# TensorE's second product of B ahead of delta, transposes and projection tiles, in a fused Mamba and ternary FFN layer on eight cores

## What was changed

In TensorE's list of a step, the second product of B for slot k+1 moves from behind the r projection tile to directly behind the down and output pieces, ahead of the delta, transpose, x and r tiles. The first product, the sums for psY, and the down and output pieces stay ahead of it. What each half computes, and the semaphores it waits for, stay the same.

The diff also writes the tables of steps in another form: functions that gave the tile of a step (at_x, at_r, at_down, at_out, ...) become dictionaries (x_at, r_at, acc_at, ...), with the same steps. By the code read side by side, every tile keeps its step, and the order on the other engines stays as it was. Cut to TensorE's list:

```diff
                 if 0 <= k + 1 < NSLOT:
                     b_product(k + 1, 0)
...
-                if at_down(k) is not None:
...
-                if at_out(k) is not None:
...
+                for kind, key, part in acc_at.get(k, []):
...
+                    mm.then_inc(pe_tile if part == 3 else pe_wf, 1)
+                if 0 <= k + 1 < NSLOT:
+                    b_product(k + 1, 1)
                 if at_dt(k) is not None:
                     D = at_dt(k)
...
                     mm.then_inc(pe_tile, 1)
-                if at_x(k) is not None:
-                    c, q = at_x(k)
+                if k in x_at:
+                    c, q = x_at[k]
                     ps = bank(("x", (c, q)))
...
-                if at_r(k) is not None:
-                    c, q = at_r(k)
+                if k in r_at:
+                    c, q = r_at[k]
                     ps = bank(("r", (c, q)))
...
                     mm.then_inc(pe_tile, 1)
-                if 0 <= k + 1 < NSLOT:
-                    b_product(k + 1, 1)
                 for w2, d in ((0, 5), (1, 7)):
```

More of the change, by code:

```diff
@@ L110, in build_program @@
     NSLOT = 64 * NSC
-    FS, FL = 113, 52
-    K0, K1 = -68, max(NSLOT + 64, FS + FL * NSC + 24)
+    FS = 113
+    K0, K1 = -68, NSLOT + 64
     STEPS = range(K0, K1)
     LAG = 4
+    XO = [-26 + 4 * q for q in range(16)]
+    RO = [-24 + 4 * q for q in range(16)]
+    SO = [-17 + 8 * b for b in range(8)]
+    GS = [113 + 52 * g for g in range(NSC)]
+    GO = [4 * f for f in range(8)]
+    TO = [35 + i for i in range(8)]
+    DO = [41 + i for i in range(16)]
+    OO = [15 + 4 * (i // 4) + i % 4 // 2 for i in range(16)]
+    OL = [5 + 4 * (i // 4) + i % 4 // 2 for i in range(16)]
+    LO = (1, 26)
     AHEAD = 2
@@ L184, in nextc @@
         return c if 0 <= c < NSC else None
[L186 to L218, removed]
+    x_at = {-44 + q: (0, q) for q in range(16)}
+    r_at = {-10 + q: (0, q) for q in range(16)}
+    us_at = {-41 + 2 * b: (0, b) for b in range(8)}
+    rs_at = {-7 + 2 * b: (0, b) for b in range(8)}
+    for q in range(16):
+        x_at[6 + 2 * q] = r_at[7 + 2 * q] = (1, q)
+    for c in range(2, NSC):
+        for q in range(16):
+            x_at[64 * (c - 1) + XO[q]] = (c, q)
+            r_at[64 * (c - 1) + RO[q]] = (c, q)
+    for b in range(8):
+        us_at[11 + 4 * b] = rs_at[11 + 4 * b] = (1, b)
+        for c in range(2, NSC):
+            us_at[64 * (c - 1) + SO[b]] = rs_at[64 * (c - 1) + SO[b]] = (c, b)
     def at_chunk(k, s):
@@ L249, in at_ln, with starts_group @@
         c, s = k // 64 + 2, k % 64
[L250 to L271, removed]
+        return 2 * c + LO.index(s) if 2 <= c < NSC and s in LO else None
+    gu_at, gt_at, acc_at = {}, {}, {}
+    for g in range(NSC):
+        for f in range(8):
+            for i in range(4):
+                gu_at[GS[g] + GO[f] + i] = (g, f, i // 2, i % 2)
+        for i in range(8):
+            gt_at[GS[g] + TO[i]] = (g, i)
+        for i in range(16):
+            acc_at.setdefault(GS[g] + DO[i], []).append(("dn", (g, i // 8, i // 4 % 2), i % 4))
+            o = OO[i] if g + 1 < NSC else OL[i]
+            acc_at.setdefault(64 * (g + 1) + o, []).append(("out", (g, i // 8, i // 4 % 2), i % 4))
+    assert max(acc_at) + 4 < K1
+    def starts_group(k):
+        return gu_at[k][0] if k in gu_at and gu_at[k][1:] == (0, 0, 0) else None
     A0, Q0 = 2, 71
@@ L336, in build_program @@
     for k in STEPS:
-        if at_down(k) is not None:
[L338 to L344, removed]
+        for kind, key, part in acc_at.get(k, []):
+            if part == 0:
+                rot = hold((kind, key))
+            wp_no[kind, key + (part,)] = len(wp_free)
+            if part == 3:
+                end((kind, key))
+                wp_free.append(("tile", tile_no[kind, key] + 1))
             else:
@@ L364, in build_program @@
             rot = place(("tr", at_tr(k)))
-        if at_x(k) is not None:
-            rot = place(("x", at_x(k)))
-            if at_x(k)[0] >= 1:
-                wp_no["x", at_x(k)] = len(wp_free)
+        if k in x_at:
+            rot = place(("x", x_at[k]))
+            if x_at[k][0] >= 1:
+                wp_no["x", x_at[k]] = len(wp_free)
                 wp_free.append(None)
-        if at_r(k) is not None:
-            rot = place(("r", at_r(k)))
-            if at_r(k)[0] >= 1:
-                wp_free[wp_no["x", at_r(k)]] = ("tile", tile_no["r", at_r(k)] + 1)
+        if k in r_at:
+            rot = place(("r", r_at[k]))
+            if r_at[k][0] >= 1:
+                wp_free[wp_no["x", r_at[k]]] = ("tile", tile_no["r", r_at[k]] + 1)
         if at_ln(k, 5) is not None:
@@ L385, in build_program @@
             rot = place(("ws", 2))
[L386 to L389, removed]
+        if k in gt_at:
+            rot = place(("gt", gt_at[k]))
+        if k in gu_at:
+            g, f, col, m = gu_at[k]
             rot = place(("gu", (g, f, col, m)))
@@ L404, in build_program @@
     for k in STEPS:
[L405 to L408, removed]
+        for kind, key, part in acc_at.get(k, []):
+            if part == 0:
+                start_at[kind, key] = k
+            if part == 3:
+                end_at[kind, key] = k
     f_no, s_no = {}, {}
@@ L534, in _ @@
                 w = k + AHEAD
[L535 to L549, removed]
+                for kind, key, part in acc_at.get(w, []):
+                    c, f, m = key
+                    if kind == "dn":
+                        if (c, f, m, part) == (0, 0, 0, 0):
+                            for b in range(4):
+                                sp.wait_ge(wq_out[b], 16 * 24)
+                        wload(("dn", (c, f, m, part)), s_w8.ap()[2, f * 4 + part])
+                    else:
+                        if (c, f, m, part) == (0, 0, 0, 0):
+                            sp.wait_ge(wo_out[0], 16 * 16)
+                            sp.wait_ge(wo_out[1], 16 * 16)
+                        wload(("out", (c, f, m, part)), s_wout.ap()[f, part])
+                if w in x_at and x_at[w][0] >= 1:
+                    c, q = x_at[w]
                     if (c, q) == (1, 0):
@@ L553, in _ @@
                     wload(("x", (c, q)), s_win.ap()[q])
-                if at_gu(w) is not None and at_gu(w)[3] == 0:
-                    g, f, col, _ = at_gu(w)
+                if w in gu_at and gu_at[w][3] == 0:
+                    g, f, col, _ = gu_at[w]
                     if g == 0:
@@ L565, in _ @@
                     sp.dma_start(xt[i % 2][:], xh.ap()[2 + i * 128:2 + (i + 1) * 128, :]).then_inc(xt_in[i % 2], 16)
-                if at_ffn(k + 8) is not None and at_ffn(k + 8)[1] == 0:
-                    g = at_ffn(k + 8)[0]
+                if starts_group(k + 8) is not None:
+                    g = starts_group(k + 8)
                     sp.wait_ge(xqs_out, 16 * (g + 1))
@@ L605, in _ @@
                     sp.dma_start(s_xq.ap()[i // 2], xqs[:]).then_inc(xqs_out, 16)
-                for kind, at, last in (("dn", at_down(k - 2), 3), ("out", at_out(k - 2), 1)):
-                    if at is None or at[3] != last:
+                for kind, key, part in acc_at.get(k - 2, []):
+                    if part != 3:
                         continue
[L609 to L612, removed]
+                    c, f, m = key
+                    sp.wait_ge(*evicted((kind, key)))
+                    if (kind, key) in f_no:
+                        u = f_no[kind, key]
                         sp.dma_start(s_mm.ap()[c * CH + m * 128:c * CH + (m + 1) * 128, f * 512:(f + 1) * 512],
@@ L699, in b_product @@
                 mm.then_inc(pe_dbu, 1)
+            acc_bank = {}
             t.wait_ge(const_in, 16 * 6)
@@ L720, in _ @@
                     mm.then_inc(pe_sum, 1)
[L721 to L743, removed]
+                for kind, key, part in acc_at.get(k, []):
+                    c, f, m = key
+                    if part == 0:
+                        acc_bank[kind] = bank((kind, key))
+                        if kind == "dn":
+                            t.wait_ge(*evicted(("gt", (c, 4 * m + 3))))
+                            t.wait_ge(*evicted(("gt", (c, 4 * m + 2))))
+                            t.wait_ge(*evicted(("gt", (c, 4 * m + 1))))
+                            t.wait_ge(*evicted(("gt", (c, 4 * m))))
+                        else:
+                            t.wait_ge(ve_gate, 16 * (c + 1))
+                    w = weight((kind, key + (part,)))
+                    if kind == "dn":
+                        for kb in range(8 * part, 8 * part + 8):
+                            mm = t.matmul(acc_bank[kind][:], guT[:, m * INNER + kb * 128:m * INNER + (kb + 1) * 128],
+                                          w.bitcast(FP8)[:, kb % 8 * 512:(kb % 8 + 1) * 512],
+                                          start=(kb == 0), stop=(kb == 31))
+                    else:
+                        for kq in range(4 * part, 4 * part + 4):
@@ L831, in _ @@
```

(61 more changed lines are left out.)

17 lines of the change are left out of this document (6 added, 11 removed).

## The computation

```python
def _L0_attn_ref(x, W_in, b_in, conv_w, conv_b, W_x, W_dt, b_dt, A_log, W_out, b_out):
    xr = x @ W_in.T + b_in                         # 1024 -> 2 * 2048
    xc, res = jnp.split(xr, 2, axis=-1)
    # causal depthwise convolution of xc with 3 taps gives h
    u = jax.nn.silu(h + conv_b)
    dlt, Bm, Cm = jnp.split(u @ W_x.T, [64, 80], axis=-1)
    delta = jax.nn.softplus(dlt @ W_dt.T + b_dt)
    dA = jnp.exp(jnp.einsum('bld,dn->bldn', delta, -jnp.exp(A_log)))   # n = 16 states
    dBu = jnp.einsum('bld,bln,bld->bldn', delta, Bm, u)
    # chunks of 256 tokens, zero start: carry = dA * carry + dBu; y = sum_n carry * C
    y = y * jax.nn.silu(res)
    return y @ W_out.T + b_out

def _L0_ffn_ref(x, w_gate, w_up, w_down):          # 1024 -> 4096 -> 1024
    # _bitlinear: activations to 8 bits by row maximum, weights to {-1, 0, 1} by mean
    gate = jax.nn.silu(_bitlinear(x, w_gate))
    up = _bitlinear(x, w_up)
    return _bitlinear(gate * up, w_down)

xn = _layernorm(x, axis=-1)
x = x + _L0_attn_ref(xn, ...) + _L0_ffn_ref(xn, ...)
```

## Where the time went without the edit

| | |
|---|---|
| time, median of 3 runs | 2362.16 us (2361.88 to 2362.82) |
| the profiled execution | 2363.51 us |
| its span, slowest core (core 4) | 2362.0 us |
| spans of the 8 cores | 2341.6 to 2362.0 us |
| granted TensorE clock, mean of core 4 | 0.890 |
| TensorE matmul busy | 1778.1 us (75%) |
| VectorE busy | 1783.1 us (75%) |
| ScalarE busy | 1798.9 us (76%) |
| GpSimd busy | 1471.8 us (62%) |
| chain that ended last | PE 28%, ACT 23%, issue 15%, DVE 13%, DMA 12% |
| VectorE scans idle before, for psDB | 88.7 us |
| TensorE products of B idle before, for a scan | 239.1 us |

### One profiled run, no edit

How to read it: one execution, slowest core, us unless ns; L and a number is a source line. 1 busy time by engine, 2 the same in 40 slices (tenths; PEclk the granted TensorE clock), 3 DMA queues, 4 the chain that set the end, 5 groups by cost and what they waited for, 6 DMA issues and landing times.

```text
span 2362.0 us, 46097 instructions; the slowest of 8 cores (2341.6 to 2362.0 us)
## 1 busy us (share of the span) xinstructions
PE 1778.1 (75%) x11276; PEld 1079.4 (46%) x11276; DVE 1783.1 (75%) x2151; ACT 1798.9 (76%) x3382; POOL 1471.8 (62%) x868
## 2 busy tenths in 40 slices
PE   4356655554567789967897898789888989979977
PEld 2234433332434455544454455445455545545442
DVE  5379999755667777985797779777877987986970
ACT  4499978877989777984797669767876977976850
POOL 2146567678877665774467556755575766786670
PEclk9577777777788999999998999899999999999998
DMA  9969999697896675318532584364645365338427
GB/s 283 277 203 297 279 283 294 193 310 250 262 273 215 222 248 181 132 64 266 198 126 90 180 282 138 108 185 151 222 129 189 113 228 184 130 103 272 143 67 273
DMA packets 160469, 474.93 MB, mean 201 GB/s; under 512 B 20485, under 2 KB 37141, under 8 KB 160154
## 3 DMA queue, kind: packets, MB, share of 16 engines
q1 hardware_dynamic: 160218, 471.99, 62.8%
HBM read 425.70 MB, written 46.22 MB: 200 GB/s over the span
## 4 chain that ended last, share of the span: by engine, by line
PE 28%; ACT 23%; issue 15%; DVE 13%; DMA 12%; POOL 4%; SPq 3%; DVEq 1%; ACTq 1%; POOLq 0%
ACT dAb L885 11%; DVE hbuf L1050 8%; PE psD L846 6%; PE psD L732 5%; DMA s_w<-guT 5%; PE psY L718 3%; PE psDB L695 3%; PE psD L775 3%; PE psD L783 3%; PE psD L745 3%; ACT guT L1027 2%; ACT L885 2%; POOL hCall L1321 2%; DMA s_mm<-xrel 2%; ACT L914 1%
## 5 line engine op out<-in xcount | busy, mean ns | idle before, releaser
L1321 POOL TENSOR_TENSOR hCall<-hbuf,Cball 128x1024 bf16<-128x1024 bf16 x512 | 1086.7, 2126 | 599.3 <-DVE hbuf L1050 588.4
L1050 DVE TENSOR_TENSOR_SCAN hbuf<-dAb,psDB 128x512 bf16<-128x512 bf16 x1024 | 1202.6, 1206 | 134.6 <-PE psDB L695 88.7
L885 ACT ACTIVATE dAb<-delta_t,alneg 128x255 bf16<-128x255 bf16 x2048 | 857.4, 494 | 2.5 <-DVE hbuf L1050 0.6
L695 PE MATMUL psDB<-diagall,duT 128*128 128x256 bf16 x2048 | 407.7, 291 | 253.4 <-DVE hbuf L1050 239.1
L846 PE MATMUL psD<-wring,xqf 128*128 128x512 fp8e4 x2048 | 500.1, 388 | 40.6 <-ACT gsb L931 19.4
L695 PEld LDWEIGHTS psDB<-diagall,duT 128*128 128x128 bf16 x2048 | 191.0, 102 | 406.5 <-issue 318.9
L718 PE MATMUL psY<-hCall,eye 128*128 128x256 bf16 x2048 | 339.2, 292 | 13.1 <-DVE gated L1224 13.1
L846 PEld LDWEIGHTS psD<-wring,xqf 128*128 128x128 bf16 x2048 | 198.1, 100 | 255.3 <-issue 76.8
L732 PE MATMUL psD<-wring,guT 128*128 128x512 fp8e4 x1024 | 250.2, 389 | 35.0 <-DMA wring<-s_w 22.9
L718 PEld LDWEIGHTS psY<-hCall,eye 128*128 128x128 bf16 x2048 | 210.5, 104 | 58.3 <-issue 18.4
L775 PE MATMUL psD<-xnsc,wring 128*128 128x258 bf16 x1024 | 155.8, 302 | 81.3 <-DVE delta_t L1104 37.6
(11 more groups left out here) (131 smaller groups left out, 1943.1 us busy)
## 6 DMA issues: line engine op xcount, KB each, us to landing
wring<-s_w SPq DMA_DIRECT2D x256, 512.0 KB, 6.0
wring<-s_wout SPq DMA_DIRECT2D x128, 512.0 KB, 6.8
wring<-s_win SPq DMA_DIRECT2D x112, 512.0 KB, 7.1
gu<-w_ffn SPq DMA_DIRECT2D x104, 512.0 KB, 8.9
guT<-w_ffn SPq DMA_DIRECT2D x88, 512.0 KB, 7.5
s_w<-guT SPq DMA_DIRECT2D x96, 128.0 KB, 6.0
gu<-w_inh SPq DMA_DIRECT2D x17, 512.0 KB, 15.3
xt<-xh SPq DMA_DIRECT2D x16, 512.0 KB, 8.1
```

Of the source, the lines that this page charges most:

```text
L695: mm = t.matmul(psDB[(2 * n + h) % 3][:].rearrange("p (n t) -> p n t", n=2)[:, :, tb * 128:(tb + 1) * 128], duT[Q // 2 % RT][:, (Q % 2 * 2 ...
L885: s.activation(dAb[n % RDA][:, i * CH + 1:(i + 1) * CH], delta_t[Q // 2 % RD][:, Q % 2 * CH + 1:(Q % 2 + 1) * CH], AF.Exp, bias=0.0, scale ...
L1050: v.tensor_tensor_scan(hbuf[k % RH][:, h * 512:(h + 1) * 512], dAb[k % RDA][:, h * 512:(h + 1) * 512], psDB[(2 * k + h) % 3][:], 0.0, ALU. ...
L1321: g_.tensor_tensor(hC[k % RHC][:], hbuf[k % RH][:], Cbc[u % RUN][:], ALU.mult).then_inc(po_mul, 1)
```

## Measured

Run time went up by 1.2%.

| | before | changed |
|---|---|---|
| time, median | 2362.49 us (4 runs, 2361.88 to 2411.05) | 2390.17 us (4 runs, 2385.83 to 2398.98) |
| ratio | | 1.0123, interval 1.0085 to 1.0160 |
| measured again on another chip | 2369.0 us (mean of 21) | 2385.2 us (mean of 3), ratio 1.0081, interval 1.0052 to 1.0110 |
| median span of cores 0 to 3, profiled execution | 2348.4 us | 2375.8 us |

The change makes the kernel slower, by about 1%, where 9 us less was forecast (range 2330 to 2373 us).

A forecast was written before the change was run, and what follows sets the result against it. No single engine was taken to bound the main loop: TensorE, VectorE and ScalarE each 75 to 76% busy, TensorE's program order mattering. Terms -7 - 8 + 6 = -9 us gave 2353 us, range 2330 to 2373.

The forecast's parts named there:

- A product fills the hole ahead of an x tile that waits for its bank: -7 us: Where a projection tile's bank waits for VectorE's delta eviction, B's second product fills TensorE's hole: 7 of at most 14 us.
- VectorE waits less for products of B: -8 us: After 700 us, VectorE's 78.9 us of waits for B products shrink by 30 us; 8 us reach the end.
- Projection tiles slip behind the product's wait, mostly into slack: +6 us: Where VectorE is behind, projection tiles stand behind a wait, delaying ScalarE's conv and gate evictions, mostly in slack: 6 us.
- a way to the other side: TensorE's 75.2 us of scan waits mostly move ahead of projection tiles; 20 us or more back, 2375 us; slower 0.23.
- TensorE's clock: Rival from the follow-up experiments, no chance given: more waits ahead of projection tiles keep TensorE at its lower clock longer.
- Late delta tiles: Follow-up explanation for steps without an x tile, no chance given: delta tiles behind the product make their +4.5 us.

## Looking back

### Why the prediction was wrong

The forecast was 2353 us, 9 us faster; the kernel took 2390.17 us, ratio 1.0123, and on a second chip 1.0081. The main cause: the second product of B now stands ahead of the x projection tile, and the x tile is wanted sooner than the product. With the product moved in the steps with an x tile alone the mean span of the cores grew by 14.7 +-2.2 us, and with it moved in all other steps alone by 4.5 +-2.5 us; the whole change made it 21.0 +-2.2 us (each against the kernel before on the same chip).

The forecast was a sum of three terms.

*A product fills the hole ahead of an x tile that waits for its bank: -7 us.* The hole was filled. TensorE's idle time ahead of x tiles fell from 81.3 to 50.9 us. No gain from it is seen at the end: TensorE's wait for scans at the products rose at the same time, from 239.1 to 279.5 us, and with the product moved in the x steps alone, where these holes are, the mean span grew by 14.7 us, though the holes were as much filled (80.2 to 42.5 us on one core). In such a hole TensorE waited for VectorE, and filling it did not make VectorE come sooner.

*VectorE waits less for products of B: -8 us.* It did: 88.7 us went to 68.8 us on the page. The step that failed is that part of this reaches the end. With the product moved in all steps but those with an x tile VectorE's idle time ahead of scans fell by 15.2 us (128.8 to 113.6), and rose by 12.5 us ahead of delta, 6.3 us ahead of gate/up and 8.5 us ahead of down evictions. (Some of the rise can be the chip; a kernel in the old order but for a wait ahead of x, on that same chip, had 130.9, 69.8, 51.7 and 50.5 us, which leaves -17.3 us at scans against +9.9, +5.8 and +9.8 us.) In one place core 1 lost a wait of 0.88 us for a product and waited 0.82 us more for the down piece and 0.21 us more for delta right behind it. TensorE set the pace there, and a scan served sooner only made VectorE arrive sooner at the next tile that TensorE had not finished.

*Projection tiles slip behind the product's wait, mostly into slack: +6 us.* This is the other step that failed: the term was mis-sized, and its mechanism was half seen. The prediction named the wait for VectorE's scan. With that wait alone put ahead of the x tile, and every product in its old place, the mean span grew by 5.4 +-1.8 us, close to the 6 us. What was not counted is that the tile is late by the product's own 0.22 us even where nothing waits. The prediction took the order of two independent pieces of work on TensorE as free wherever TensorE has no wait. It isn't: behind the x tile hangs a chain of TensorE 1.06 us, ScalarE's tap 0.56 us and VectorE's convolution, and VectorE does this convolution ahead of the scan that the product feeds. Around one such convolution two scans are 4.97 us apart before and 5.19 us changed, with VectorE now 0.35 us idle ahead of it. Two matmuls of the same length put ahead of x in the old order, with no wait, gave the same +0.22 us there, and left VectorE 14.9 us more idle ahead of convolutions over the run (113.3 to 128.2 us). With the product moved in the x steps it also was 128.2 us. The same two matmuls ahead of the r tile left that wait at 113.3 us. In the steps right behind an x tile, where the convolution is, these two matmuls ahead of x cost as much as the whole change: 16.0 us each, summed over steps 38 to 421.

The sizes don't close fully. The two extra matmuls cost 7.6 us ahead of r and 12.5 us ahead of x. Ahead of r they delay the product of B that stands behind it (VectorE's idle time ahead of scans grew from 128.8 to 139.6 us), ahead of x they don't (128.4 us). So the length ahead of x is worth at least the difference, 4.9 +-1.4 us, and at most 12.5 us. With the 5.4 us of the wait that makes 10.3 to 17.9 us, and 14.7 us were measured. How length and wait share them is open: no kernel had both without the product.

TensorE takes its matmuls in the order of the program, and that is why a product that waits holds a tile that could run: in one step, where VectorE was busy with layer norm, the product stood 3.16 us for VectorE's scan, and the x tile started 4.60 us behind the sums ahead of it, where it had been 0.85 us. The Trainium skill says the same (PSUM — Partial Sum Buffer, section "Engine vs sequencer instructions"): matmuls start and complete in program order. The trace agrees with it here. From there ScalarE carries the delay on, since it too waits at its tap: 4.14 instead of 2.26 us, and one x tile later VectorE waits 6.96 instead of 4.12 us for it.

The prediction also named a way to the other side: TensorE's waits for scans move ahead of projection tiles, ScalarE slips with them, and the kernel takes 2375 us (chance of slower 0.23). That is true for a part of the loss, the 5.4 us of the wait. It counted the waits that move and not the length of what moves.

Of the other explanations, TensorE's clock is out: in the second profiled execution of the changed kernel it spent 504.8 us at the lower of its two levels, against 500.9 us before, and with the product moved in the x steps alone 499.0 us. Late delta tiles are not the small part either: with only r tiles behind the product 4.3 +-1.7 us stayed. There VectorE's idle time ahead of delta rose from 67.2 to 75.3 us. One place shows the way: the r tile is 0.22 us late, ScalarE's eviction of it with it, and VectorE's delta, which waits for ScalarE's next work, 0.21 us. Whether this chain makes the whole of the small part is open, as no run took ScalarE out of it.

### What to carry to other kernels

When two independent pieces of work stand next to each other on an in-order engine, ask which of them the consumer wants first, and look for it in the consumer's own order: here VectorE does the convolution, then the scan, so the tile belongs ahead of the product. An idle gap that ends with "waits for the product" shows only what came last; count a shorter wait as time won only if the engine behind it has nothing else to wait for right after. The semaphore wait of a piece moves with it and holds everything behind it, so put the piece with the latest release behind those that can already run.

### What the runs showed of the hardware

The length of single steps repeats closely. 331 of the 511 steps of the changed kernel kept their length within 0.01 us on the median of eight cores, and 22 grew by 0.20 to 0.24 us, where a product takes 0.22 us from its start to the next instruction's. So a difference of 1% in time could be found step by step in two traces, where the totals of idle time per engine only hinted at it. Steps that became shorter have to be counted too: a growth of 1.07 us in one step stood right behind a loss of 0.86 us in the step ahead.

Identical programs differed between chips by more than the parts that were looked for: the kernel before had a mean span of 2360.0 +-1.6 us on one and 2353.8 +-0.8 us on another. Each part has to be compared with the kernel before on its own chip.
